# The shared expert moved out of the attention stage, its sums into the final merge: a two-layer transformer block on one core

## The chip, the cores and the metric

One core of a Trainium2 chip. The time is device microseconds of one execution, the median of several runs. The profiler gives one more execution, instruction by instruction; its span runs from the first to the last instruction.

## The reference

Four blocks on `x` (4 x 1024 tokens of 256, in all 4096 rows): an FFT-correlation cross attention, a mixture of 8 experts, and then the two that matter here:

```
x = x + tanh(g_xattn[1]) * L1_xattn(layernorm(x), ctx)         # 16 heads, 77 keys
x = x + tanh(g_ffn[1])   * L1_ffn(layernorm(x))
L1_ffn(t): logits = t @ gate_w.T;  top 4 of 32 experts, softmax weights, renormalised
           routed = sum over the 4 experts of w * (silu(t @ G_e) * (t @ U_e)) @ D_e
           shared = (silu(t @ Gs) * (t @ Us)) @ Ds              # hidden width 128, every token
           return routed + shared
```

## The kernel before

Tokens go in 32 tiles of 128; CHUNK is 512 tokens, so there are CHUNKS = 8. The kernel has four stages, each a `Block` of five instruction streams; at its end every engine drains and a barrier follows. The third and the fourth are of interest.

**Third stage, attention (L1527 on).** `steps_pipelined` runs 35 steps. In step n the engines work on the scores of tile n, the values of tile n-1, the routing of tile n-2 and the dispatch of tile n-3, in an order written out by hand:

- PE: prefix sums for the places (L1945 to L1947), scores (L1882 to L1884 on `wqk`), the shared expert's down product of tile n-3 (L1952), transposes of the normalised `rows` (L1957) and of `att` (L1922), the shared gate and up products (L1967) and the router logits (L1970) from `xbT`, then the output projection (L1882 to L1884 on `vwo`).
- ACT: exponentials of the heads in groups of 6, 6 and 4 (L1658), `xbT` out of PSUM (L1668), `attT_hi` (L1645 to L1648), `xa_hi` (L1635), a tanh for the shared silu (L1682), the router's exponentials (L1684).
- DVE: adds the attention result to the residual in `x` (L1781), layer norms, the maxima `mx` that ACT's exponentials wait for (L1722), `attT_lo` (L1737), the top-4 choice, the shared expert's `hid` and `actS` (L1845, L1850), the scaling of the heads (L1749), and `x += tanh(g) * shared` (L1816, semaphore `sd_added`).
- POOL: small steps of the layer norms, and per tile four indirect DMAs (L1621) that place the rows into the experts' slots in DRAM (`slots_d`).
- SP: loads, and once `sd_added` allows, each finished tile of `x` to the output (L1568).

**Fourth stage, experts (L2004 on).** `experts_pipelined` runs E1 + 2 = 34 steps over 32 experts of CAP = 256 slots. SP loads rows and weights, 8 experts ahead. In step s PE transposes the rows of expert s (L2091), multiplies gate and up of s-1 (L2100) and down of s-2 (L2109); ACT makes silu (L2049) and copies (L2054), DVE the product (L2065) and the weighted output `expert_out` (L2071). POOL adds it by two indirect DMAs an expert (L2031), even experts into the output (`result`), odd ones into `acc_d`; before an expert's it waits for those of the expert two before. At the end POOL adds `acc_d` to the output with four direct DMAs, DRAM to DRAM (L2039).

Of the kernel before, what the change touches and what calls it, by code (L numbers as in the profile page):

```python
# [15 lines left out]
P = 128  # L16
# [82 lines left out]
def build(nc, io):  # L99
    root = ExitStack()  # L100
    with root:
        def sem(name):
            return root.enter_context(nc.semaphore(name))
# [1336 lines left out]
        wd = sb("expert_down", [P, NB, D], at=late)  # L1440
        in4 = x_in
        base4 = [16 + 16 * len(range(j, BLOCKS, NX)) for j in range(NX)] + [16 + 32 * E0 // 2] * 2

        three = ExitStack()
        with three:
# [9 lines left out]
            sgu = sb("shared_gate_up", [P, KD, 2 * P], at=three)  # L1455
            sdn = sb("shared_down", [P, D], at=three)
# [6 lines left out]
            y0 = sb("first_expert_rows", [P, CT, K0, D], at=three)  # L1463

            ln = {}
            for s in "ab":
# [8 lines left out]
            xbT = sb("xbT", [P, 2, KD, P], at=three)  # L1475
# [18 lines left out]
            thg = sb("thg", [P, 2, P], at=three)  # L1494
            hid = sb("hid", [P, 2, P], at=three)
            actS = sb("actS", [P, 2, P], at=three)
# [11 lines left out]
            thg_ready, actS_ready, sd_mm, sd_added = (sem("thg_ready"), sem("actS_ready"),  # L1508
                                                             sem("sd_mm"), sem("sd_added"))
# [17 lines left out]
            with nc.Block() as block:  # L1527
                @block.sync
                def _(sp):
# [24 lines left out]
                    for n in range(TILES):  # L1554
# [12 lines left out]
                        sp.wait_ge(sd_added, n + 1)  # L1567
# [63 lines left out]
                def _(act):  # L1631
# [30 lines left out]
                    def step(n, par, scores, values, routes, dispatch):  # L1662
                        if scores:
                            exps(n, par, 0)
                        if routes:
                            act.wait_ge(b_T, n - 1)
                            want(act, r_mm, n - 3)
                            act.activation(xbT[:, par, :, :].rearrange("p k t -> p (k t)"), bank[:, 6, 0:D], ACT.Copy)\  # L1668
                               .then_inc(b_xT, 1)
# [9 lines left out]
                        if routes:  # L1679
                            act.wait_ge(r_out, n - 1)  # L1680
                            want(act, actS_ready, n - 3)
                            act.activation(thg[:, par, :], bank[:, 7, 0:P], ACT.Tanh, scale=0.5).then_inc(thg_ready, 1)  # L1682
# [5 lines left out]
                    steps_pipelined(first, step)  # L1688

                @block.vector  # L1690
                def _(dve):
# [79 lines left out]
                    def step(n, par, scores, values, routes, dispatch):  # L1771
# [42 lines left out]
                        if dispatch:  # L1814
# [23 lines left out]
                        if routes:  # L1838
# [4 lines left out]
                            dve.wait_ge(thg_ready, r + 1)  # L1843
# [321 lines left out]
```

## Time and profile before

| | |
|---|---|
| median of 3 runs | 1163.88 us (1161.33 to 1164.81) |
| the profiled execution | 1165.31 us, its span 1163.6 us |
| PE, DVE, ACT, POOL busy | 921, 647, 464, 531 us |
| attention stage, tiles in step | about 607 to 953 us |
| barrier ahead of the experts | 989.6 us |
| experts' scatters | 1003.3 to 1136.4 us |
| merge and end | 1136.9 to 1163.6 us |

Busy times are sums over the span, and the stages have different limits, so the stretches are read one by one. In the profile L12 is line 12 of the kernel; PE is TensorE's matmuls, PEld its weight loads, DVE VectorE, ACT ScalarE, POOL GpSimd, SP SyncE. A releaser in square brackets names what ended an idle time.

### The profile page before, as it was taken

What the parts mean: (1) busy time and instruction counts of PE and PEld (TensorE: products, weight loads), DVE (VectorE), ACT (ScalarE), POOL (GpSimd) and SP (SyncE); (2) the same over time, 40 slices, a digit from 0 to 9 for tenths busy, and PEclk for the clock granted to TensorE, in tenths of its full rate; (3) what the DMA queues carried; (4) which work ended last, traced back from release to release, by engine and by line L of the source; (5) the groups of instructions that cost most, each with busy time, mean ns of one, the idle gap of its engine ahead of it and who ended that gap; (6) DMA issues with size and microseconds to landing.
All of it is one profiled execution on the core that took longest, in us unless ns stands there. A gap on an engine that the chain in (4) does not pass through costs nothing. (4 is left out here: it accounts for less than half of the span.)

```text
span 1163.6 us, 19225 instructions
## 1 busy us (share of the span) xinstructions
PE 921.2 (79%) x5657; PEld 781.3 (67%) x5657; DVE 647.4 (56%) x2295; ACT 463.9 (40%) x1745; POOL 531.2 (46%) x588
## 2 busy tenths in 40 slices
PE   5997737999999688888169999999999983898800
PEld 3653426878887587777158888888888872787600
DVE  3504025666766556565258888888888872343300
ACT  1314532233322155544146565656666650232200
POOL 2300021455555436555435654545454543367881
PEclk8978976888988699999589999999999996899955
DMA  9514760678776877666597931531333000799867
GB/s 307 184 57 135 218 196 20 145 222 215 225 220 193 216 217 242 221 214 216 174 186 149 250 100 52 191 105 52 109 101 123 11 15 9 218 282 237 134 70 149
DMA packets 156665, 185.56 MB, mean 159 GB/s; under 512 B 15908, under 2 KB 136890, under 8 KB 156563
## 3 DMA queue, kind: packets, MB, share of 16 engines
q1 hardware_dynamic: 108722, 117.67, 34.8%
q0 software_dynamic: 30656, 46.46, 18.0%
q10 hardware_dynamic: 17184, 20.19, 5.1%
q8 instruction: 48, 0.79, 0.3%
q14 instruction: 55, 0.44, 0.1%
HBM read 96.19 MB, written 103.63 MB: 172 GB/s over the span
## 5 line engine op out<-in xcount | busy, mean ns | idle before, releaser
L1658 ACT ACTIVATE att<-bank,mx 128x77 f32<-128x77 f32 x512 | 159.9, 349 | 120.3 <-DVE mx L1722 120.3
L1621 POOL DMA_INDIRECT slots_d<-rows,place x128 | 128.3, 1002 | 76.6 <-DVE place L1810 45.7
L1658 ACT ACTIVATION_READ_ACCUMULATOR att<-bank,mx 128x1 f32 x512 | 118.2, 231 | 0.0
L916 POOL DMA_INDIRECT y_d<-rows,targets x78 | 79.4, 1018 | 70.9 <-DVE rows L1260 47.4
L1882 PE MATMUL bank<-vwo_hi,attT_hi 128*128 128x256 f32 x320 | 93.3, 291 | 0.0
L1883 PE MATMUL bank<-vwo_lo,attT_hi 128*128 128x256 f32 x320 | 90.3, 282 | 0.0
L1884 PE MATMUL bank<-vwo_hi,attT_lo 128*128 128x256 f32 x320 | 90.2, 282 | 0.0
L1737 DVE TENSOR_TENSOR attT_lo<-bank,attT_hi 128x512 fp32r<-128x512 f32 (+2 forms) x128 | 58.5, 480 | 50.4 <-ACT attT_hi L1648 22.7
L1882 PE MATMUL bank<-wqk_hi,xa_hi 128*128 128x462 f32 (+1 forms) x192 | 71.2, 371 | 7.6 <-DVE xa_lo L1727 7.6
L1282 PE MATMUL bank<-wd_hi,act_hi 128*128 128x256 f32 (+1 forms) x206 | 70.1, 340 | 1.1 <-POOL act_lo L877 1.1
L883 POOL DMA_INDIRECT slots_d<-rows,place x64 | 63.7, 995 | 15.8 <-issue 15.7
L1884 PE MATMUL bank<-wqk_hi,xa_lo 128*128 128x462 f32 (+1 forms) x192 | 67.7, 353 | 0.0
L1883 PE MATMUL bank<-wqk_lo,xa_hi 128*128 128x462 f32 (+1 forms) x192 | 67.7, 353 | 0.0
L2031 POOL DMA_INDIRECT result<-expert_out,target_rows x32 | 49.7, 1554 | 33.1 <-DVE expert_out L2071 19.2
L1284 PE MATMUL bank<-wd_hi,act_lo 128*128 128x256 f32 (+1 forms) x206 | 64.2, 312 | 0.0
L1283 PE MATMUL bank<-wd_lo,act_hi 128*128 128x256 f32 (+1 forms) x206 | 64.1, 311 | 0.0
L2100 PE MATMUL bank<-expert_rowsT,expert_gate_up 128*128 128x256 f32 x256 | 62.6, 389 | 0.5 <-ACT expert_rowsT L2054 0.5
L1282 PE MATMUL bank<-x_hi,wgu_hi 128*128 128x512 f32 x128 | 55.1, 430 | 8.7 <-DVE prod L1132 5.2
L1883 PEld LDWEIGHTS bank<-vwo_lo,attT_hi 128*128 128x128 f32 x320 | 61.0, 191 | 0.0
L1882 PEld LDWEIGHTS bank<-vwo_hi,attT_hi 128*128 128x128 f32 x320 | 60.9, 190 | 0.0
L877 POOL TENSOR_TENSOR act_lo<-prod,act_hi 128x512 fp32r<-128x512 f32 x32 | 43.0, 1344 | 39.0 <-ACT act_hi L947 38.8
L1884 PEld LDWEIGHTS bank<-vwo_hi,attT_lo 128*128 128x128 f32 x320 | 60.7, 190 | 0.0
(302 smaller groups left out, 2725.1 us busy)
## 6 DMA issues: line engine op xcount, KB each, us to landing
expert_gate_up<-in_wgu SPq DMA_DIRECT2D x40, 256.0 KB
rows<-slots_d SPq DMA_DIRECT2D x39, 260.0 KB
slots_d<-zrow SPq DMA_DIRECT2D x8, 1168.0 KB
expert_rows<-slots_d SPq DMA_DIRECT2D x32, 292.0 KB
x_res<-y_d POOLq DMA_DIRECT2D x14, 512.0 KB, 12.3
expert_down<-in_wd SPq DMA_DIRECT2D x40, 128.0 KB
wqk_d<-wqk SPq DMA_DIRECT2D x32, 154.0 KB, 3.1
vwo_d<-vwo SPq DMA_DIRECT2D x16, 308.0 KB
```

The source lines that it names most:

```text
L883: pool.indirect_dma_start(slots0_d, bass.IndirectOffsetOnAxis(ap=place0[:, c % 3, i:i + 1], axis=0), rows_of(c)[:, i, :], None, bounds_che ...
L916: pool.indirect_dma_start(y0_d, bass.IndirectOffsetOnAxis(ap=tgt0[:, s % NY0, b:b + 1], axis=0), y_rows(s, b), None, bounds_check=T * K0 - ...
L1282: pe.matmul(to, a_hi, b_hi, start=start, stop=False)
L1283: pe.matmul(to, a_hi, b_lo, start=False, stop=False)
L1284: return pe.matmul(to, a_lo, b_hi, start=False, stop=stop)
L1621: pool.indirect_dma_start(slots_d, bass.IndirectOffsetOnAxis(ap=place[:, 1 - par, k:k + 1], axis=0), rows[:, 1 - par, :], None, bounds_che ...
L1658: last = act.activation(att[:, par, h * S:(h + 1) * S], bank[:, a, i * S:(i + 1) * S], ACT.Exp, scale=-1.0, bias=mx[:, par, h:h + 1], accu ...
L1737: last = dve.tensor_tensor(attT_lo[0:p1, cols], bank[0:p1, 3 + g % 2, at:at + w * P], attT_hi[0:p1, cols].bitcast(F32), ALU.subtract)
L1882: pe.matmul(to, a_hi, b_hi, start=start, stop=False)
L1883: pe.matmul(to, a_hi, b_lo, start=False, stop=False)
L1884: return pe.matmul(to, a_lo, b_hi, start=False, stop=stop)
L2100: last = pe.matmul(bank[:, 2 + q, half * CAP:(half + 1) * CAP], wgu[:, m, k, half * P:(half + 1) * P], xgT[:, q, k, :], start=k == 0, stop ...
```

## The change

The layer 1 shared expert leaves the attention steps. `xbT` now holds all 4096 tokens, feature-major (32 KB a partition; the first expert rows `y0` use its last part before that is written). The shared expert runs on chunks of 512 tokens: gate and up as four matmuls of 512 columns, silu on ACT, the product on DVE, down as four matmuls of 256 columns, then DVE writes tanh(g) times the result over the chunk of `x`, once that has been stored. Three chunks run at the end of the third stage, behind the last step; the other five between the experts: up, silu and product behind steps 4, 9, 14, 19 and 24, down and output one step later. The output stores wait for the attention's addition (`av_added`).

The even experts now go to `acc_d` and the odd ones to the output. The four DRAM-to-DRAM adds are gone. Once the even experts have landed, SP reads `acc_d` back in 8 parts of 512 tokens into two buffers; DVE adds each to the chunk of `x`; POOL adds that chunk to the output with an accumulating DMA, one a chunk, behind the odd experts' scatters.

```diff
+        def shared_up_job(pe, c):
+            at = shared_banks(c)
+            if c > EARLY_SHARED:
+                pe.wait_ge(sh_out, SH + c)
+            for half in range(2):
+                for k in range(KD):
+                    last = pe.matmul(bank[:, at + half, :], sgu[:, k, half * P:(half + 1) * P],
+                                     xbT[:, k, c * CHUNK:(c + 1) * CHUNK], start=k == 0, stop=k == KD - 1)
+            last.then_inc(sh_mm, 1)
+        def shared_silu_job(act, c):
+            act.wait_ge(sh_mm, c + 1)
+            want(act, sh_hid, c)
+            act.activation(shS[:], bank[:, shared_banks(c), :], ACT.Silu).then_inc(sh_silu, 1)
+        def shared_hidden_job(dve, c):
+            dve.wait_ge(sh_silu, c + 1)
+            want(dve, sh_down, c)
+            dve.tensor_tensor(actS[:], shS[:], bank[:, shared_banks(c) + 1, :], ALU.mult).then_inc(sh_hid, 1)
+        def shared_down_job(pe, c):
+            at = shared_banks(c)
+            pe.wait_ge(sh_hid, c + 1)
+            for t in range(CT):
+                last = pe.matmul(bank[:, at + t // 2, (t % 2) * D:(t % 2 + 1) * D], actS[:, t * P:(t + 1) * P], sdn[:],
+                                 start=True, stop=True)
+            last.then_inc(sh_down, 1)
+        def shared_out_job(dve, c):
+            at = shared_banks(c)
+            dve.wait_ge(sh_down, c + 1)
+            dve.tensor_scalar(x[:, c * CT:(c + 1) * CT, :], bank[:, at:at + 2, :].rearrange("p a (t n) -> p (a t) n", n=D),
+                              tg[:, 3:4], None, ALU.mult).then_inc(sh_out, 1)
...
 attention, sync:
-                        sp.wait_ge(sd_added, n + 1)
+                        sp.wait_ge(av_added, n + 1)
 attention, scalar:
-                            act.activation(thg[:, par, :], bank[:, 7, 0:P], ACT.Tanh, scale=0.5).then_inc(thg_ready, 1)
...
+                    for c in range(EARLY_SHARED):
+                        shared_silu_job(act, c)
 attention, vector:
-                            dve.wait_ge(sd_mm, m + 1)
-                            dve.scalar_tensor_tensor(tile(m), bank[:, 5, D:2 * D], tg[:, 3:4], tile(m), ALU.mult, ALU.add)\
-                               .then_inc(sd_added, 1)
...
-                            half = chain.mark(dve.scalar_tensor_tensor(hid[:, par, :], thg[:, par, :], 1.0, bank[:, 7, 0:P],
-                                                                       ALU.add, ALU.mult))
...
-                            dve.scalar_tensor_tensor(actS[:, par, :], hid[:, par, :], 0.5, bank[:, 7, P:2 * P],
-                                                     ALU.mult, ALU.mult).then_inc(actS_ready, 1)
...
+                    for c in range(EARLY_SHARED):
+                        shared_hidden_job(dve, c)
+                    dve.wait_ge(out_stored, 16 * TILES)
+                    for c in range(EARLY_SHARED):
+                        shared_out_job(dve, c)
 attention, tensor:
-                            pe.matmul(bank[:, 5, D:2 * D], actS[:, mp, :], sdn[:], start=True, stop=True).then_inc(sd_mm, 1)
...
-                            for half in range(2):
-                                for k in range(KD):
-                                    last = pe.matmul(bank[:, 7, half * P:(half + 1) * P], sgu[:, k, half * P:(half + 1) * P],
-                                                     xbT[:, par, k, :], start=k == 0, stop=k == KD - 1)
...
+                    for c in range(EARLY_SHARED):
+                        shared_up_job(pe, c)
+                    for c in range(EARLY_SHARED):
+                        shared_down_job(pe, c)
 experts:
+            def rows_part(sums, q):
+                return sums[0:T, :].rearrange("(n p) d -> p n d", p=P)[:, q * CT:(q + 1) * CT, :]
+            def shared_at(s, phase):
+                c = EARLY_SHARED + (s - 4) // 5
+                return c if s >= 4 and (s - 4) % 5 == phase and c < CHUNKS else None
...
+                    sp.wait_ge(added4[0], 16 * BLK * (E1 // 2))
+                    for q in range(CHUNKS):
+                        want(sp, summed, q - 1)
+                        sp.dma_start(other[:, q % 2, :, :], rows_part(acc_d, q)).then_inc(other_in[q % 2], 16)
...
-                        total = (out, acc_d)[e % 2]
+                        total = (acc_d, out)[e % 2]
...
-                    for odd in range(2):
-                        pool.wait_ge(added4[odd], 16 * BLK * (E1 // 2))
-                    for q in range(4):
-                        part = slice(q * T // 4, (q + 1) * T // 4)
-                        pool.dma_start(out[part, :], acc_d[part, :], accum_op=ALU.add,
-                                       max_dma_last_dim=4096).then_inc(merged, 16)
+                    pool.wait_ge(added4[1], 16 * BLK * (E1 // 2))
+                    for q in range(CHUNKS):
+                        pool.wait_ge(summed, q + 1)
+                        pool.dma_start(rows_part(out, q), x[:, q * CT:(q + 1) * CT, :], accum_op=ALU.add).then_inc(merged, 16)
...
+                    for q in range(CHUNKS):
+                        dve.wait_ge(other_in[q % 2], 16 * (q // 2 + 1))
+                        dve.wait_ge(sh_out, SH + q + 1)
+                        dve.tensor_tensor(x[:, q * CT:(q + 1) * CT, :], x[:, q * CT:(q + 1) * CT, :], other[:, q % 2, :, :], ALU.add)\
+                           .then_inc(summed, 1)
```

## Rows read from the trace of the kernel before

**Rows 1.** Stretches: length; PE, PEld, DVE, ACT, POOL busy (count); clock, DMA share, GB/s.
```profile
861.72:873.19 11.47, 10.68 (x79) 9.70 (x78) 9.75 (x42) 7.30 (x40) 5.75 (x8) 1.00 0.06 16
1020.00:1040.00 20.00, 20.00 (x106) 17.64 (x106) 8.91 (x27) 5.24 (x12) 12.71 (x9) 1.00 1.09 291
```

**Rows 2.** Waits from 700 to 950 us: us in total, times, the longest.
```profile
ACT att L1658 <- DVE mx L1722: 78.1, 22, 3.6
DVE attT_lo L1737 <- ACT attT_hi L1648: 15.8, 13, 1.6
```

**Rows 3.** Timeline of one attention step: start, us, engine, line, operation.
```profile
863.82 0.33 ACT L1658 ACTIVATE att<-bank,mx 128x77 f32<-128x77 f32 x1 [3.56 <-DVE mx L1722]
...
868.66 0.37 ACT L1647 ACTIVATE attT_hi<-bank 128x128 fp32r<-128x128 f32 x1
...
866.10 1.16 PE L1967 MATMUL bank<-xbT,shared_gate_up 128*128 128x128 f32 x8 [0.35 <-ACT xbT L1668]
...
870.09 0.06 DVE L1841 MEMSET t<- 128x4 f32 x1
870.20 0.09 DVE L1842 MATCH_VALUE_LOAD tk<-t,lg 128x8 f32 x1
870.27 0.18 DVE L1842 MATCH_REPLACE8 tk<-t,lg 128x32 f32<-128x32 f32 x1
...
870.68 0.29 DVE L1850 SCALAR_TENSOR_TENSOR actS<-hid,bank 128x128 f32<-128x128 f32 x1
870.89 0.17 DVE L1853 TENSOR_TENSOR cum<-cum,mselb 128x32 bf16<-128x32 bf16 x1
...
871.34 1.12 DVE L1749 TENSOR_TENSOR att<-att,den 128x924 f32<-128x924 f32 x1
```

**Rows 4.** Timeline of PE at the end of the attention stage.
```profile
967.35 2.07 PE L1967 MATMUL bank<-xbT,shared_gate_up 128*128 128x128 f32 x8 [0.47 <-ACT xbT L1668]
```

**Rows 5.** The stage boundary: PE's last products, POOL's drain, the experts' first stretch.
```profile
971.74 0.20 PE L1945 MATMUL bank<-mselb,tri 128*128 128x32 bf16 x1 [1.62 <-DVE actS L1850]
...
L1527 POOLq DRAIN  x1: 9207/9207/9207, 980.2 to 980.2; - x1
...
992.50:997.10 4.60, 4.58 (x15) 3.67 (x16) 0.16 (x1) 1.88 (x2) 0.00 (x0) 0.50 0.94 312
```

**Rows 6.** The chain that ended last, early in the expert stage: start, us, what.
```profile
1004.94 1.73 PE bank L2100 x8
1006.67 0.86 PE bank L2109 x4
```

**Rows 7.** Timeline of the expert stage: DVE's output 4; POOL's experts 4, 6, 24.
```profile
1013.63 0.88 DVE L2071 TENSOR_SCALAR expert_out<-bank,expert_rows 128x256 f32<-128x256 f32 x2
...
1021.33 1.55 POOL L2031 DMA_INDIRECT result<-expert_out,target_rows  x1 [1.95 <-DVE expert_out L2071]
...
1030.49 1.55 POOL L2031 DMA_INDIRECT result<-expert_out,target_rows  x1 [2.02 <-DVE expert_out L2071]
...
1104.43 1.55 POOL L2031 DMA_INDIRECT result<-expert_out,target_rows  x1 [0.30 <-issue]
```

**Rows 8.** The end: chain, stretches of scatters and of the merge, POOL's last drain.
```profile
1132.61 3.76 DMA acc_d<-expert_out,target_rows
...
1136.95 3.77 POOL result L2039 x4
...
1120.00:1132.00 12.00, 0.00 (x0) 0.00 (x0) 0.00 (x0) 0.00 (x0) 10.17 (x7) 0.50 0.65 74
1142.00:1146.00 4.00, 0.00 (x0) 0.00 (x0) 0.00 (x0) 0.00 (x0) 0.00 (x0) 0.50 1.07 213
...
L2004 POOLq DRAIN  x1: 3243/3243/3243, 1160.1 to 1160.1; - x1
```

**Rows 9.** Stretches near the end of the attention stage, columns as in rows 1.
```profile
952.70:956.10 3.40, 1.18 (x6) 0.78 (x7) 2.67 (x12) 0.00 (x1) 0.80 (x2) 1.00 0.00 0
956.10:959.50 3.40, 3.40 (x19) 3.40 (x17) 1.38 (x2) 1.58 (x3) 2.46 (x3) 0.50 0.13 39
```

More of the change, by code:

```diff
@@ L1440, in build, with shared_banks @@
         wd = sb("expert_down", [P, NB, D], at=late)
+        xbT = sb("xbT", [P, KD, T], at=late)
+        sgu = sb("shared_gate_up", [P, KD, 2 * P], at=late)
+        sdn = sb("shared_down", [P, D], at=late)
+        shS = sb("shared_silu", [P, CHUNK], at=late)
+        actS = sb("shared_hidden", [P, CHUNK], at=late)
+        sh_mm, sh_silu, sh_hid, sh_down = sem("shared_mm"), sem("shared_silu_ready"), sem("shared_hid"), sem("shared_down_mm")
+        sh_out, SH = lg_out, CHUNKS
+        EARLY_SHARED = 3
         in4 = x_in
         base4 = [16 + 16 * len(range(j, BLOCKS, NX)) for j in range(NX)] + [16 + 32 * E0 // 2] * 2
+        def shared_banks(c):
+            return 2 * c if c < EARLY_SHARED else 6
+        def shared_up_job(pe, c):
[27 more added lines that the diff above has]
+                              tg[:, 3:4], None, ALU.mult).then_inc(sh_out, 1)
         three = ExitStack()
@@ L1462, in build @@
             outrow = sb("outrow", [P, TILES], I32, at=three)
-            y0 = sb("first_expert_rows", [P, CT, K0, D], at=three)
+            y0 = xbT[:, KD - 1, T - CT * K0 * D:].rearrange("p (n k d) -> p n k d", n=CT, k=K0)
             ln = {}
@@ L1474, in build @@
             rows = sb("rows", [P, 2, ROW], at=three)
-            xbT = sb("xbT", [P, 2, KD, P], at=three)
             att = sb("att", [P, 2, HS], at=three)
@@ L1666, in step @@
                             act.wait_ge(b_T, n - 1)
-                            want(act, r_mm, n - 3)
-                            act.activation(xbT[:, par, :, :].rearrange("p k t -> p (k t)"), bank[:, 6, 0:D], ACT.Copy)\
+                            act.activation(xbT[:, :, (n - 2) * P:(n - 1) * P], bank[:, 6, 0:D].rearrange("p (k t) -> p k t", k=KD),
+                                           ACT.Copy)\
                                .then_inc(b_xT, 1)
@@ L1964, in step @@
                             want(pe, pos_read, m + 1)
-                            for half in range(2):
-                                for k in range(KD):
-                                    last = pe.matmul(bank[:, 7, half * P:(half + 1) * P], sgu[:, k, half * P:(half + 1) * P],
-                                                     xbT[:, par, k, :], start=k == 0, stop=k == KD - 1)
                             for k in range(KD):
-                                last = pe.matmul(bank[:, 7, 256:256 + E1], xbT[:, par, k, :], wr1[:, k, :],
+                                last = pe.matmul(bank[:, 7, 256:256 + E1], xbT[:, k, r * P:(r + 1) * P], wr1[:, k, :],
                                                  start=k == 0, stop=k == KD - 1)
@@ L1993, in build @@
             y = sb("expert_out", [P, NY, BLK, D], at=four)
+            other = sb("other_sum", [P, 2, CT, D], at=four)
+            other_in = [sem("other_in0"), sem("other_in1")]
+            def rows_part(sums, q):
[3 more added lines that the diff above has]
+                return c if s >= 4 and (s - 4) % 5 == phase and c < CHUNKS else None
             added4, spare_ready, merged = [sem("even_added"), sem("odd_added")], sem("spare_ready"), sem("merged")
+            summed = sem("summed")
             g_T, g_xT, g_mm, g_silu, g_hid, g_down, g_y, targets = (
```

29 lines of the change are left out of this document (11 added, 18 removed).

## The prediction

> **What bounds the kernel now.** I read the busy table by stages first [rows 1], then the waits of the attention stage [rows 2], one of its steps on three engines [rows 3], and last the chain that ended last, from the stage boundary to the end [rows 5 to 8].
>
> In an attention step PE is busy for 10.7 of 11.47 us, which looks like a PE bound [rows 1]. The waits say otherwise: the long ones are ACT's exponentials on DVE's `mx` (3.6 us a step) and DVE's `attT_lo` on ACT's `attT_hi` (1.2 us); nobody there waits long for PE [rows 2]. One step shows the loop. DVE's `mx` starts ACT's exponentials at 863.82; ACT then runs without a break (6 heads, `xbT`, two evictions, 6 heads) to the last eviction at 868.66; DVE waits for that and is then packed until the next step [rows 3]. DVE -> ACT -> DVE closes the period of 11.47 us (most steps take that; some are stretched by a wait on a scatter). PE follows with little slack.
>
> The expert stage is POOL's: an expert takes it two scatters of 1.55 us, 1.86 us apart, so 3.71 us, while PE paces 3.03 us while nothing holds it [rows 6, 7]. From expert 4 at 1021.33 to the last one's end at 1134.2 POOL takes 112.8 us for 28 x 3.71 = 104 [rows 7, 8], the rest waiting for landings, while DMA is full [rows 1]. Then comes the merge, DMA alone: 4 MiB from 1136.95 to the last landing near 1160 [rows 8].
>
> **The change part by part.** My sum is against the profiled execution (1165.31 us, span 1163.6) and is carried over to the median, 1163.88.
>
> *Out of the attention step.* PE loses L1967 (0.99 us of issue, 1.16 busy [rows 3]) and L1952 (0.43). DVE loses `hid`, `actS` and L1816; ACT the tanh. Of these only `hid` and `actS` lie in the closed loop; L1816 stands ahead of a wait of DVE on ACT, and the tanh behind the last eviction. They don't give back their issue slots in full (0.19 and 0.21 us): `mselb` must still wait for the MATCH_REPLACE8 that ends at 870.45, `cum` for `mselb`. With 0.05 us for a semaphore on DVE (memset end 870.15 to the next at 870.20) `mselb` (0.18 us) starts at 870.50, ends at 870.68, and `cum` moves from 870.89 to 870.73 or so: 0.15 us a step [rows 3]. Bounds 0 and 0.40. I take 0.15 x 28 steps = -4.2 us (0 to -11). What is late next is the same loop, with PE's slack grown from 0.4 to some 1.8 us a step.
>
> *The end of the attention stage.* With no scores left the chain does run through PE: rows -> transposes -> `xbT` -> L1967 -> L1970 -> top 4 -> places. L1967 there runs at 1.2 GHz, 1.86 us from 967.35 to L1970 [rows 4]. One step earlier the same eight, at that clock too [rows 9], stand ahead of the last output projection; 1.2 us net, an estimate, since the projection then meets more of the slow clock. With 0.15 from `hid` and `actS`: -3.2 us (-2 to -4).
>
> *The gap.* PE's last place product starts at 971.74. POOL places four scatters, then its DRAIN takes 9.2 us, and the barrier opens near 989.5, 17.8 us later [rows 5]. Three chunks now run before that barrier. At full clock a group of 8 matmuls of 256 columns takes 1.73 us, so a chunk's 512-column gate/up takes 3.46 and its down product 2 x 0.86 = 1.73 [rows 6]: 5.19 us, three are 15.6. PE enters at 1.2 GHz; behind 992.52 that lasted 4.6 us [rows 5], so +2.3: PE ends 0.25 + 17.9 us behind its start. DVE's last output (1024 columns, nearest row 924 in 1.12 us [rows 3], so 1.2) and its end-of-block drain (0.5) follow: barrier at +19.9 against +17.8, **+2.2 us** (0 if the clock rises at once; +15 if it stays at 1.2 GHz: 31.2 us of PE work). The silu table load lies in ACT's idle time. The output stores now wait for L1781 instead of L1816, so they leave SP's queue earlier; the loads behind them too. PE then idles until the rows arrive, so I give it no warm start.
>
> *Between the experts.* Five chunks, 5.19 us each, all behind an expert's own work on PE, ACT and DVE. Output e=4 was ready at 1014.5, each later one 3.03 us on where nothing holds PE, plus the chunks so far: e=4 at 1014.5 + 5.2 = 1019.7, POOL took it at 1021.33; e=24 at 1014.5 + 20 x 3.03 + 26 = 1101.1, POOL took it at 1104.43 [rows 7]. So the cover holds with 2 to 5 us to spare, and a slower PE asks for its loads more slowly in the stretch where DMA is full [rows 1], which lets scatters land sooner. If POOL followed PE it would be at e=24 by 1102, 2.4 us early. I take -1 us (-3; +4 if each of the five inserts makes POOL wait 1 us, since POOL cannot win that back). DVE's own waits on a shared product (about 5 us in one step) delay only work that PE reaches later.
>
> *The merge.* Now the even sums are read into SBUF (SP, behind the last even scatter), added by DVE, and eight POOL DMAs add `x` into `out`. That is **more DMA work**: before, one pass of 4.19 MB that adds, in 4 KB pieces; now a plain read of 4.19 MB, and a pass that adds 4.19 MB in 1 KB pieces, since a row of `out` is 1 KB and a partition's four rows lie 128 KB apart. Prices at a full share of the engines: the 4 KB pass 213/1.07 = 199 GB/s [rows 8]; plain reads 312/0.94 = 332 GB/s [rows 5]. For 1 KB adds the scatters alone give 74/0.65 = 114 GB/s [rows 8]; out of the full stretch, 291 GB/s at share 1.09 with 58 GB/s of scatters (two experts in 9.16 us [rows 7], so 4.4 of 262 KB in 20 us) and the rest plain, I get 0.39 of share for 58, 149 GB/s [rows 1]. I take 149, since the merge keeps the engines full as that stretch did; ends 114 and 199. Work: 4.19/0.332 = 12.6 plus 4.19/0.149 = 28.1 = 40.7 us, over 1.09 = 37.3. The reads start 4 us earlier than the old merge: e=30's last scatter is issued at 1128.90 and lands 3.76 us later, as the last one does [rows 8], first packets at 1134. About 1.5 us pass with little to move, between the first reads and the first add that POOL may issue. End of packets 1134 + 37.3 + 1.5 = 1172.8, POOL's DRAIN from 1173.5, end 1176.9 against 1163.6: **+13.3 us** (+6.9 at 199 GB/s, +21 at 114). DVE's eight adds (1.2 us) and POOL's issues lie beside the DMAs, which take 4.7 us a chunk.
>
> The Trainium skill ("DMA: Bandwidth & Descriptors", section Specifications) puts line rate at pieces of 512 B and more, so 1 KB adds should be no dearer than 4 KB ones. By that rule the merge costs +6.9 instead of +13.3. The rows, with 114 to 149 against 199 GB/s, don't agree with it.
>
> *Sum:* -4.2 - 3.2 + 2.2 - 1 + 13.3 = **+7.1 us**: span 1170.7, the profiled execution 1172.4, the median **1171.0**.
>
> **The rivals.**
> 1. *Cheap adds.* 1 KB pieces cost what 4 KB pieces do (199 GB/s). Sum +0.7: 1164.6. For it: the same engines and the same payload. Against it: the scatter rows. If DVE also gives back its full slots (-11 instead of -4.2), -6.1: 1158.
> 2. *PE bounds the attention step after all.* Then 0.99 + 0.43 = 1.4 us x 28 steps return: -39.8 instead of -4.2, so 1135. For it: 93% busy. Against it: no long wait on PE [rows 2], and ACT and DVE close the loop alone [rows 3].
> 3. *The clock falls inside the attention stage.* PE gets three gaps a step now (before the `rows` transposes 0.5, before L1970 0.35, before the last transposes 0.8 us). It fell once in that stage, behind a stretch with PE busy for 1.18 of 3.40 us, and stayed at 1.2 GHz for 3.4 us [rows 9]. One such stretch a step costs PE 1.7 us, just its slack of 1.8; from there on the loop turns into PE's. At 0.3 us a step it is +8: 1179. The Trainium skill ("TensorE: Matmul & The Clock Gate", section A second HAM failure mode: psum-queue depth-cycling) tells that frequent short idles between groups of matmuls make the clock swing between its two levels.
> 4. *Slow end.* 1 KB adds at the 114 GB/s of the lone scatters, or the gap's chunks wholly at 1.2 GHz (+15 instead of +2.2): +15 to +20, so 1179 to 1184.
>
> **How the numbers follow.** Forecast 0.50, its own range 1164 to 1177, of which 0.10 lies within 0.3%. Rival 1: 0.23, of which 0.13 within and 0.09 faster, 0.01 slower. Rival 2: 0.07, faster. Rival 3: 0.10, slower. Rival 4: 0.10, slower. 0.3% is 3.5 us, about what a measurement of this kernel can tell from no change. Faster 0.16, same 0.23, slower 0.61. Range 1159 to 1183: it leaves out rival 2 and the outer ends of 1, 3 and 4.
>
> **What would show it.** Attention period 11.3 us with DVE still waiting on ACT's last eviction and a longer idle of PE before the `rows` transposes (right), or a period near 10.0 (rival 2), or half clock inside it (rival 3). The barrier 2 us later behind the last place product, set by DVE instead of POOL. POOL's last scatter within 4 us of 1132.6 plus what the stage starts earlier or later. From the last scatter's landing to the end some 40 instead of 27 us, DMA share at 1.0 and more, and a rate below 230 GB/s, reads included. The forecast is wrong above all if the share is full but the 1 KB adds pass at 199 GB/s, or if the attention stage shortens by more than 15 us.

## The result, and the profile after

The changed kernel took 1176.16 us (median of 4 runs, 1173.92 to 1180.54), the kernel before beside it 1162.61 us (4 runs, 1159.14 to 1164.81): ratio 1.0117, 95% interval 1.0074 to 1.0161, so 13.6 us slower. The prediction was 1171.0. The profiled execution took 1180.54 us with a span of 1178.7.

Both traces cut at the same points:

| stretch | before | after | after - before | predicted |
|---|---|---|---|---|
| start to the first addition of the attention (identical code up to the stage) | 607.1 | 611.2 | +4.1 | 0 |
| 30 attention steps | 345.9 | 340.35 | -5.6 | -4.2 |
| end: last step and on to the last place | 20.07 | 17.14 | -2.9 | -3.2 |
| last place to the barrier ahead of the experts | 16.5 | 20.5 | +4.0 | +2.2 |
| barrier to the last scatter's issue | 143.0 | 142.2 | -0.9 | -1 |
| last scatter's issue to the end | 31.0 | 47.3 | +16.3 | +13.3 |

The first line is no effect of the change: the barrier ahead of the attention stage stands between 562.4 and 574.1 us in the traces of this study, with the same code ahead of it, and from there to the first addition it takes 38.0 to 41.9 us in them, with the shared expert in the steps or without it. Without this line the change costs +10.9 us in this trace; the interval of the ratio is +8.6 to +18.7.

*The attention step.* Stretch of one step of the changed kernel, columns as in rows 1:

```profile
861.60:872.90 11.30, 10.72 (x77) 10.07 (x76) 9.10 (x37) 7.14 (x39) 5.73 (x8) 1.00 0.05 14
```

and its waits from 700 to 950 us (in total, times, the longest):

```profile
ACT att L1696 <- DVE mx L1759: 75.6, 22, 3.7
DVE attT_lo L1774 <- ACT attT_hi L1683: 15.6, 21, 1.2
DVE attT_lo L1774 <- ACT attT_hi L1686: 13.9, 12, 1.2
```

These are the waits of [rows 2] under new line numbers (L1696 was L1658, L1759 was L1722, L1774 was L1737). Without the shared expert the same two engines close the loop. The step is shorter by 0.19 us. Timeline of one step of the changed kernel:

```profile
857.23 0.48 DVE L1774 TENSOR_TENSOR attT_lo<-bank,attT_hi 128x128 fp32r<-128x128 f32 x2 [1.14 <-ACT attT_hi L1686]
...
858.33 0.18 DVE L1875 MATCH_REPLACE8 tk<-t,lg 128x32 f32<-128x32 f32 x1
...
858.55 0.18 DVE L1877 TENSOR_SCALAR mselb<-tk 128x32 bf16<-128x32 f32 x1
...
858.76 0.18 DVE L1879 TENSOR_TENSOR cum<-cum,mselb 128x32 bf16<-128x32 bf16 x1
```

`cum` now starts 0.43 us behind MATCH_REPLACE8, where it was 0.62 [rows 3]: that is the 0.19 us.

*The clock.* Before, it was 1.00 from the first addition to 953 us and fell only at the last tiles (at 956.1 [rows 9], and again at 966.4); now it falls six times before the last tiles, each time for one stretch like the second here (stretches of the changed kernel, columns as in rows 1):

```profile
783.60:787.00 3.40, 2.11 (x16) 1.59 (x14) 2.53 (x10) 3.36 (x18) 1.78 (x3) 1.00 0.04 13
787.00:790.40 3.40, 3.28 (x16) 3.26 (x17) 2.17 (x13) 2.63 (x17) 2.68 (x5) 0.51 0.19 72
790.40:793.80 3.40, 3.40 (x27) 3.23 (x27) 3.32 (x14) 1.12 (x8) 0.50 (x1) 0.98 0.11 44
967.60:971.30 3.70, 3.70 (x6) 1.61 (x6) 1.14 (x6) 0.58 (x1) 2.79 (x4) 0.50 0.03 0
```

Ahead of the fall PE was busy for 2.11 of 3.40 us; then it ran at 1.2 GHz. The last line is the first part of the gap, also at 1.2 GHz.

*The gap.* Timeline of the changed kernel at the stage boundary:

```profile
967.63 12.43 PE L1461 MATMUL bank<-xbT,shared_gate_up 128*128 128x512 f32 x24
...
979.90 1.89 PE L1479 MATMUL bank<-shared_down,shared_hidden 128*128 128x256 f32 x8
...
981.89 0.69 DVE L1473 TENSOR_TENSOR shared_hidden<-shared_silu,bank 128x512 f32<-128x512 f32 x1 [7.35 <-PE bank L1479]
982.64 1.99 PE L1479 MATMUL bank<-shared_down,shared_hidden 128*128 128x256 f32 x8 [0.85 <-DVE shared_hidden L1473]
...
985.34 3.66 DVE L1487 TENSOR_SCALAR x_res<-bank,tanh_gates 128x1024 f32<-128x1024 f32 x3
985.48 1.99 PE L1479 MATMUL bank<-shared_down,shared_hidden 128*128 128x256 f32 x8 [0.85 <-DVE shared_hidden L1473]
```

and the instructions of the stage's end (duration in ns three times, then the start):

```profile
L1565 POOLq DRAIN  x1: 9207/9207/9207, 976.1 to 976.1; - x1
...
L1565 DVEq DRAIN  x1: 1523/1523/1523, 987.5 to 987.5; - x1
...
L1565 DVEq EVENT_SEMAPHORE  x1: 21/21/21, 989.2 to 989.2; - x1
```

POOL is through at 985.3. DVE's last output ends at 989.0 and opens the barrier at 989.2. PE stands still twice for 0.85 us, because `shared_hidden` has one buffer: DVE may write the product of the next chunk only once the down product has read this one.

*The merge.* Timeline of the changed kernel behind the last scatter:

```profile
1131.37 1.55 POOL L2073 DMA_INDIRECT result<-expert_out,target_rows  x1 [0.30 <-issue]
1131.45 28.56 SPq L2062 DMA_DIRECT2D other_sum<-acc_d  x8
1137.08 1.23 DVE L2131 TENSOR_TENSOR x_res<-x_res,other_sum 128x1024 f32<-128x1024 f32 x1 [17.93 <-DMA other_sum<-acc_d]
...
1139.43 2.72 POOL L2080 DMA_DIRECT2D result<-x_res  x2 [6.51 <-DMA result<-expert_out,target_rows]
```

the chain that ended last:

```profile
1131.86 7.03 DMA other_sum<-acc_d
1138.92 1.24 DVE x_res L2131
1140.17 8.12 DMA other_sum<-acc_d
1148.31 1.24 DVE x_res L2131
1149.57 8.81 DMA other_sum<-acc_d
```

and stretches of it:

```profile
1134.00:1137.00 3.00, 0.00 (x0) 0.00 (x0) 0.00 (x0) 0.00 (x0) 0.00 (x0) 0.50 0.98 312
1137.00:1139.40 2.40, 0.00 (x0) 0.00 (x0) 1.71 (x2) 0.00 (x0) 0.00 (x0) 0.50 0.29 57
...
1150.00:1155.00 5.00, 0.00 (x0) 0.00 (x0) 1.23 (x1) 0.00 (x0) 1.72 (x2) 0.50 1.19 228
```

The first add leaves 8.1 us behind the last scatter's issue, where the old merge followed after 4.3 [rows 8]: the even sums' reads run beside that scatter, and it lands later. The late scatter is the smaller part of that: the first sum is ready only at 1138.3 (DVE's add, 1137.08 plus 1.23), and POOL waits 1.1 us more. Then the engines are full, at share 1.19 and 228 GB/s, and each read of the chain takes 7 to 9 us in turns with the adds.

### The profile page after: what moved, and what is told of

Same layout as the page of the kernel before. It is cut to its first block and busy times, and to the rows that moved or that the text cites. A ratio compares the mean times of both kernels' runs of the same rounds, so it can differ in the third digit from the quotient of the medians.

```text
span 1178.7 us, 18628 instructions
## 1 busy us (share of the span) xinstructions
PE 929.2 (79%) x5465; PEld 776.9 (66%) x5465; DVE 653.1 (55%) x2223; ACT 461.6 (39%) x1721; POOL 537.7 (46%) x592
## 5 line engine op out<-in xcount | busy, mean ns | idle before, releaser
L1696 ACT ACTIVATE att<-bank,mx 128x77 f32<-128x77 f32 x512 | 159.6, 349 | 118.3 <-DVE mx L1759 118.3
L1696 ACT ACTIVATION_READ_ACCUMULATOR att<-bank,mx 128x1 f32 x512 | 118.2, 231 | 0.0
L1913 PE MATMUL bank<-vwo_hi,attT_hi 128*128 128x256 f32 x320 | 97.4, 304 | 0.0
L1914 PE MATMUL bank<-vwo_lo,attT_hi 128*128 128x256 f32 x320 | 93.8, 293 | 0.0
L1915 PE MATMUL bank<-vwo_hi,attT_lo 128*128 128x256 f32 x320 | 93.3, 292 | 0.0
L1774 DVE TENSOR_TENSOR attT_lo<-bank,attT_hi 128x512 fp32r<-128x512 f32 (+2 forms) x128 | 58.6, 480 | 60.0 <-ACT attT_hi L1683 22.9
L1953 PE MATMUL bank<-ident,att 128*128 128x128 f32 x320 | 50.0, 289 | 27.4 <-DVE attT_lo L1774 25.0
L1913 PEld LDWEIGHTS bank<-vwo_hi,attT_hi 128*128 128x128 f32 x320 | 65.1, 204 | 0.0
L1914 PEld LDWEIGHTS bank<-vwo_lo,attT_hi 128*128 128x128 f32 x320 | 64.9, 203 | 0.0
L1915 PEld LDWEIGHTS bank<-vwo_hi,attT_lo 128*128 128x128 f32 x320 | 64.4, 201 | 0.0
L2073 POOL DMA_INDIRECT acc_d<-expert_out,target_rows x32 | 49.7, 1553 | 31.9 <-DVE expert_out L2113 14.4
## 6 DMA issues: line engine op xcount, KB each, us to landing
x_res<-y_d POOLq DMA_DIRECT2D x14, 512.0 KB, 12.6
```

The source lines that it names most:

```text
L1696: last = act.activation(att[:, par, h * S:(h + 1) * S], bank[:, a, i * S:(i + 1) * S], ACT.Exp, scale=-1.0, bias=mx[:, par, h:h + 1], accu ...
L1913: pe.matmul(to, a_hi, b_hi, start=start, stop=False)
L1914: pe.matmul(to, a_hi, b_lo, start=False, stop=False)
L1915: return pe.matmul(to, a_lo, b_hi, start=False, stop=stop)
L2073: pool.indirect_dma_start(total, bass.IndirectOffsetOnAxis(ap=target[:, e % NY, b:b + 1], axis=0), y[:, e % NY, b, :], None, bounds_check= ...
```

## The experiments

Each kernel of the first four ran beside a kernel before of 1168.16 us, e5 to e8 beside 1162.64, the last four beside 1162.0; ratios are to that. "Tail" is the time from the last scatter's issue to the end, 31.0 us before and 47.3 after. It repeats well: 31.0 to 31.1 in the traces of the five kernels with the old merge, 46.7 to 47.7 in the three with the new one unchanged (the changed kernel, e3, e8). So differences of more than about 1 us in it can be read from single traces.

**e1_merge_only.** The kernel before with the new merge alone; DVE copies the even sums:

```diff
-                        total = (out, acc_d)[e % 2]
+                        total = (acc_d, out)[e % 2]
...
-                        pool.dma_start(out[part, :], acc_d[part, :], accum_op=ALU.add,
-                                       max_dma_last_dim=4096).then_inc(merged, 16)
...
+                        pool.dma_start(rows_part(out, q), x[:, q * CT:(q + 1) * CT, :], accum_op=ALU.add).then_inc(merged, 16)
...
+                        dve.tensor_copy(x[:, q * CT:(q + 1) * CT, :], other[:, q % 2, :, :]).then_inc(summed, 1)
```

> The kernel before with only the merge changed: even experts into acc_d, odd ones into the output, acc_d read back into SBUF in 8 parts, copied by DVE over the chunk of x, and added to the output by 8 POOL DMAs in 1 KB pieces. The shared expert stays in the attention steps. Theory A (the slowdown is the merge: more DMA work, and the last scatter landing late beside the reads): from the issue of the last scatter to the end 47 us instead of 31, the whole kernel +15 to +17 us, more than the whole change costs. Rival B (the merge costs little by itself, the time goes to the gap and the inserts between the experts): within 4 us of before.

Measured: 1183.44 us, ratio 1.0128 (1.0084 to 1.0172), +15 us; tail 46.6. As expected: the merge alone makes the whole slow-down.

**e2_old_merge.** The changed kernel with the DRAM-to-DRAM merge of before (its four adds in the place of the eight, no reads of `acc_d`, no sums on DVE; the shared sums are missing from its output).

> The changed kernel with the old merge: acc_d added to the output by four DRAM-to-DRAM DMAs in 4 KB pieces. The shared sums are computed as in the changed kernel, but are left out of the output. So this is the attention, gap and expert part of the change alone. Theory A: attention -5.5, end of attention -3, gap +4, experts about -1: faster than before by 4 to 7 us. Rival B: slower than before by 6 us or more.

Measured: 1165.02 us, ratio 0.998 (0.9951 to 1.0009); the tail is 31.0 again. Its chain ends as that of before does:

```profile
1125.01 3.84 DMA result<-expert_out,target_rows
1129.42 3.76 POOL result L2077 x4
```

So the move by itself brings 2 us (between -5.7 and +1.1, so it can't be told from nothing), less than the 4 to 7 expected and than the -5.4 of the table's four lines between the first and the last. In e2's own trace these four parts give -5.3, -2.3, +4.8 and -2.7, together -5.5.

**e3_early_two.** Two chunks in the gap, six between the experts:

```diff
-        EARLY_SHARED = 3
+        EARLY_SHARED = 2
```

> The changed kernel with two chunks of the shared expert ahead of the barrier and six between the experts. Theory A (in the changed kernel the barrier waits for DVE's last output, 4 us behind POOL's drain): the barrier is POOL's again, 4 us earlier, and the sixth insert is hidden behind POOL's scatters, so 3 to 4 us faster than the changed kernel, some 9 to 10 us slower than before. Rival (an insert costs POOL what it costs PE): the gain at the barrier, 4 us, is given back by the sixth insert, 5 us: no faster than the changed kernel.

Measured: 1175.58 us, ratio 1.0056 (1.0026 to 1.0087). At the boundary (end-of-stage instructions) POOL is the last again:

```profile
L1565 POOLq DRAIN  x1: 9207/9207/9207, 978.6 to 978.6; - x1
...
L1565 DVEq DRAIN  x1: 1317/1317/1317, 983.6 to 983.6; - x1
```

The barrier opens 16.7 us behind the last place instead of 20.5 (16.5 before), and the scatters still take 128.5 us (129.1). The third chunk is what the gap could not hide, and a sixth chunk between the experts costs nothing. The ratio is lower than that of the changed kernel (1.0117), by more than the 3.8 us of the barrier, though the two intervals overlap.

**e4_reordered.** A shared expert inside the steps, with the merge of before, but off the DVE-ACT loop: DVE makes `hid` and `actS` a step later, while it would wait for ACT, and PE multiplies gate and up behind the router product.

```diff
-                            dve.scalar_tensor_tensor(actS[:, par, :], hid[:, par, :], 0.5, bank[:, 7, P:2 * P],
...
+                            dve.wait_ge(thg_ready, m + 1)
...
+                            dve.scalar_tensor_tensor(actS[:, mp, :], hid[:, mp, :], 0.5, bank[:, 7, P:2 * P],
+                                                     ALU.mult, ALU.mult).then_inc(actS_ready, 1)
```

> The kernel before with its merge and its shared expert per tile, only in another order: DVE computes hid and actS of a tile one step later, ahead of its wait for ACT, adds the shared sum in its second wait, and PE does the router product ahead of the shared gate and up product, which comes behind the last output projection once no scores are left. No DMA and no matmul is added or left out. If the loop over DVE and ACT sets the step (theory A), the step goes from 11.46 to 11.28 us and the end of the attention stage shortens by 2 to 3 us, with the old merge kept: 6 to 9 us faster than before. If PE sets the step (rival), whose work is the same, it stays at 11.46 us or grows.

Measured: 1178.88 us, ratio 1.0103 (1.0064 to 1.0142); most steps took 12.1 us. A miss. Waits from 700 to 950 us:

```profile
ACT thg L1684 <- remote: 28.6, 17, 2.0
```

and the timeline of one step:

```profile
805.90 1.16 PE L1987 MATMUL bank<-xbT,shared_gate_up 128*128 128x128 f32 x8
...
808.96 0.28 ACT L1684 ACTIVATE thg<-bank 128x128 f32<-128x128 f32 x1 [1.73 <-remote]
```

The tanh stood ahead of ACT's last exponentials and waited 1.7 us a step for the semaphore of gate and up (`gu_mm`), which PE now makes later: a new wait inside the loop. The profile names no releaser ("remote"), and the last of these matmuls is shown as over at 807.06, 1.9 us before the tanh starts. The ends of matmuls are modelled in the profile; why the semaphore came so late stays open.

**e5_late_tanh.** The same with ACT's tanh behind the step's last exponentials.

```diff
-                            act.activation(thg[:, par, :], bank[:, 7, 0:P], ACT.Tanh, scale=0.5).then_inc(thg_ready, 1)
                         if scores:
                             exps(n, par, 2)
+                        if routes:
+                            half_silu()
```

> The reordered kernel of e4 with one more move: ACT's tanh stands behind the last group of exponentials instead of ahead of the router's exponential. In e4 ACT waited up to 2.0 us there for PE's gate and up product, which now comes late in the step, and with it the loop: 12.1 us a step in most steps, though the steps without that wait took 11.27. If the loop over DVE and ACT sets the step (theory A), taking the wait out of ACT's order gives 11.28 us in nearly all steps, and with the shorter end the kernel is 6 to 9 us faster than before. If PE's order of work sets it (rival: PE has its gate and up product ahead of the output projection now, and the scores come later), it stays near 12 us and the kernel is slower than before by 10 us.

Measured: 1163.19 us, ratio 0.9994 (0.9965 to 1.0024). The step came out as expected, the whole time did not. Most steps take 11.27 to 11.37 us, with all of PE's gate and up products still in them; four took over 12. From the last addition of the attention to the last place it took 10.3 us (9.4 before, 7.4 in the changed kernel), because the last place products waited for the tanh, and that for gate and up. Timeline of e5:

```profile
974.36 1.92 PE L1985 MATMUL bank<-xbT,shared_gate_up 128*128 128x128 f32 x8
...
976.31 0.28 ACT L1684 ACTIVATE thg<-bank 128x128 f32<-128x128 f32 x1 [0.58 <-PE bank L1985]
...
976.73 0.18 PE L1950 MATMUL bank<-mselb,tri 128*128 128x32 bf16 x1 [0.46 <-ACT thg L1684]
```

**e6_add_4k.** The changed kernel with adds in 4 KB pieces, reads still in 1 KB pieces (as in e11 and e12, the rows of its output are permuted):

```diff
+            def rows_flat(sums, q):
+                return sums[q * CHUNK:(q + 1) * CHUNK, :].rearrange("(p n) d -> p n d", n=CT)
-                        pool.dma_start(rows_part(out, q), x[:, q * CT:(q + 1) * CT, :], accum_op=ALU.add)
+                        pool.dma_start(rows_flat(out, q), x[:, q * CT:(q + 1) * CT, :], accum_op=ALU.add)
```

> The changed kernel with the eight adds of x into the output in 4 KB pieces: each partition's four rows go to four rows that lie together, so the rows of the output are permuted and not the reference's. The reads of acc_d keep their 1 KB pieces. Theory A1 (the piece size makes the adds dear: 28 us of full share against 21): from the last scatter's issue to the end 41 to 43 us instead of 47.3. Rival A2 (the second pass of traffic makes it, the piece size little): no less than 46 us.

Measured: 1180.78 us, tail 51.8. Longer than the changed kernel, which neither theory had. Timeline of e6:

```profile
1149.09 1.23 DVE L2134 TENSOR_TENSOR x_res<-x_res,other_sum 128x1024 f32<-128x1024 f32 x1 [9.96 <-DMA other_sum<-acc_d]
...
1150.61 0.86 POOL L2083 DMA_DIRECT2D result<-x_res  x1 [10.32 <-DVE x_res L2134]
```

The read behind that wait takes 13.3 us in its chain, and POOL has nothing to add for 10 us, twice. The mean share from the last scatter's issue on was 0.84, against 1.02 in the changed kernel.

**e7_reads_held.** The changed kernel, in which SP's reads wait for the odd scatters too:

```diff
                     sp.wait_ge(added4[0], 16 * BLK * (E1 // 2))
+                    sp.wait_ge(added4[1], 16 * BLK * (E1 // 2))
```

> The changed kernel with SP's reads of acc_d held until the odd experts' scatters have landed too. In the changed kernel the last scatter landed 7.5 us after its issue, with the reads beside it, and the adds waited for that. Held back, it should land 3.8 us after its issue, as before the change. If the head start of the reads was worth something (theory A), the end comes 2 to 4 us later, 49 to 51 us from the last scatter's issue. If the late landing cost as much as the head start gave (rival), it stays within 1 us of 47.3.

Measured: 1175.97 us, tail 49.1: 1.8 us longer, as the first theory had it. Its reads start 3.8 us behind the last scatter's issue, when that has landed, instead of 0.1. So a head start of 3.7 us is worth 1.8: the early reads slow the last scatter, and are still worth their place.

**e8_filler.** The changed kernel with the per-tile gate and up products of before back on PE, their result unused:

```diff
+                            for half in range(2):
+                                for k in range(KD):
+                                    pe.matmul(bank[:, 7, half * P:(half + 1) * P], sgu[:, k, half * P:(half + 1) * P],
+                                              xbT[:, k, r * P:(r + 1) * P], start=k == 0, stop=k == KD - 1)
```

> The changed kernel with the eight gate and up matmuls per tile put back into PE's attention steps, their result unused; nothing on ACT, DVE or a DMA comes back. Theory A (the loop over DVE and ACT sets the step; PE has slack): the regular step stays at 11.27 us though PE has 1 us more work, and the granted clock no longer falls in the stage (in the changed kernel it fell to 1.2 GHz six times, with steps of 11.4 to 11.5 there), so the stage is 1 to 3 us shorter than in the changed kernel. Rival (PE sets the step): steps of 11.5 us or more. The end of the stage gets its 3 us back.

Measured: 1176.63 us; nearly all steps take 11.29 us, and the clock doesn't fall before the last two tiles. Forty us of e8 (columns as in rows 1):

```profile
740.00:780.00 40.00, 37.27 (x272) 34.09 (x271) 32.39 (x130) 25.82 (x141) 20.64 (x29) 1.00 0.17 59
```

and of the changed kernel:

```profile
740.00:780.00 40.00, 35.72 (x249) 32.95 (x247) 31.41 (x131) 26.47 (x145) 21.77 (x30) 0.96 0.35 120
```

PE's own work is free there in both directions. The thirty steps took 339.25 us against 340.35, so the six falls of the clock cost 1 to 2 us (around a fall two steps take 11.36 and 11.50 us, 0.3 more than two of 11.28). With the same attention code it fell eight or nine times in e2, e3, e6, e10 and e11, and their thirty steps took 340.3 to 341.1 us. From the last addition to the last place it was 9.1 us instead of 7.4, so gate and up do stand in the chain at the end.

**e9_late_up.** e5 with gate and up of tiles 30 and 31 behind the place products, in banks 0 and 1:

```diff
+            def gu_bank(r):
+                return max(7 * (r < TILES - 2), r - (TILES - 2))
-                            pe.wait_ge(thg_ready, m + 1)
+                            if n <= TILES:
+                                pe.wait_ge(thg_ready, m + 1)
...
+                        if n > TILES:
+                            shared_up(m, mp)
```

> Built on e5_late_tanh: a shared expert inside the attention steps, the merge of before; in the last two steps the gate and up products of tiles 30 and 31 go behind the place products, into PSUM banks that the scores have left free, and the place products no longer wait for the tanh. The theory (the end of the attention stage is a chain through PE and ACT, in which gate, up and tanh stand; the steps are DVE's and ACT's loop): steps of 11.3 us as in e5, and from the last addition of the attention to the last place some 7.4 us (as in the changed kernel) instead of 9.4 (before) and 10.3 (e5). Steps 30 x 0.18 = 5.4 us and the end 2 us: ratio to the kernel before about 0.994, if the waits for output stores that stretched steps in e5 stay away. The rival (that chain is the layer norm, the router and the top 4 alone, gate and up stand beside it): 9.4 us or more, ratio 0.996 to 1.

Measured: 1162.45 us, ratio 0.9995 (0.996 to 1.0029). Timeline of e9:

```profile
967.98 0.42 DVE L1788 TENSOR_TENSOR x_res<-x_res,bank 128x256 f32<-128x256 f32 x1 [1.43 <-PE bank L1892]
...
975.79 0.17 DVE L1817 CAST place<-slot 128x4 int32<-128x4 f32 x1
```

From the last addition to the last place it is 7.8 us, as expected. The steps gave nothing all the same, and the ratio misses the 0.994 forecast: six of them took 11.9 to 12.9 us, 6 us over the others together. Waits of e9 from 607 to 968 us:

```profile
DVE rows L1760 <- DMA slots_d<-rows,place: 7.6, 6, 1.9
```

It is the wait for a tile's placing scatters before its `rows` buffer is written again, 3.8 us in the kernel before and 2.3 in the changed one over about the same stretch. It accounts for part of the 6 us. Why those scatters land later in e5 and e9 wasn't tried.

**e10_adds_1k, e11_adds_4k, e12_both_4k.** The merge taken apart: e10 has the adds alone in 1 KB pieces, e11 the adds alone in 4 KB pieces, e12 reads and adds both in 4 KB pieces.

The edit of e10, whose output lacks the even experts' sums (e11 has e6's besides):

```diff
-                        sp.dma_start(other[:, q % 2, :, :], rows_part(acc_d, q)).then_inc(other_in[q % 2], 16)
...
-                        dve.wait_ge(other_in[q % 2], 16 * (q // 2 + 1))
...
-                        dve.tensor_tensor(x[:, q * CT:(q + 1) * CT, :], x[:, q * CT:(q + 1) * CT, :], other[:, q % 2, :, :], ALU.add)\
-                           .then_inc(summed, 1)
+                        dve.tensor_copy(other[:, q % 2, q % CT, q:q + 1], x[:, q * CT, 0:1]).then_inc(summed, 1)
```

and that of e12, beside e6's:

```diff
-                        sp.dma_start(other[:, q % 2, :, :], rows_part(acc_d, q)).then_inc(other_in[q % 2], 16)
+                        sp.dma_start(other[:, q % 2, :, :], rows_flat(acc_d, q)).then_inc(other_in[q % 2], 16)
```

> The changed kernel without the reads of acc_d and without DVE's additions: the eight accumulating DMAs of 0.5 MB, in pieces of 1 KB, run alone; the even experts' sums are missing from the output. It prices the adds. If a 1 KB add costs more than a 4 KB one, as my sum had it (149 GB/s at a full share of 1, and 114 by the lone scatters): 4.19 MB at 1.09 x 149 = 162 GB/s, 26 us of packets, 34 at 114 GB/s. If it costs the same as the 4 KB pass of before (213 GB/s at share 1.07): 20 us. Last scatter's issue to the end 3.8 us of landing, the packets and 4 to 5 us: about 34 (or 42) against 28 us.

> As e10_adds_1k, with pieces of 4 KB (four rows of the output are taken from one partition, so the output's rows are permuted besides). If piece size is what counts: 4 to 12 us shorter than e10, packets in 20 us or less. If it doesn't count: within 1 us of e10. If it is the source in SBUF that counts against a source in DRAM: both alike, and both off the 20 us of the merge of before.

> The changed kernel with the reads of acc_d and the adds both in pieces of 4 KB (the output's rows are permuted). e6_add_4k, with the adds alone at 4 KB, was longer than the changed kernel (51.8 against 47.3 us from the last scatter's issue to the end), with idle DMA while DVE waited for reads. If that came from reads in 1 KB pieces that take turns with adds in 4 KB pieces, equal pieces bring the turns back: 43 to 47 us and no idle stretch. If 4 KB adds hold up the reads whatever their pieces: again 50 us or more with the same idle stretches.

Measured: 1165.88, 1160.07 and 1173.29 us, one execution each. Stretches of e10:

```profile
1145.00:1150.00 5.00, 0.00 (x0) 0.00 (x0) 0.00 (x0) 0.00 (x0) 0.08 (x1) 0.50 1.23 193
1150.00:1155.00 5.00, 0.00 (x0) 0.00 (x0) 0.00 (x0) 0.00 (x0) 0.00 (x0) 0.50 1.24 196
```

and of e11:

```profile
1140.00:1145.00 5.00, 0.00 (x0) 0.00 (x0) 0.00 (x0) 0.00 (x0) 0.00 (x0) 0.50 1.07 211
1145.00:1150.00 5.00, 0.00 (x0) 0.00 (x0) 0.00 (x0) 0.00 (x0) 0.00 (x0) 0.50 1.06 211
```

| | last scatter's issue to POOL's drain | mean share in it | tail |
|---|---|---|---|
| before (DRAM to DRAM, 4 KB) | 27.5 | 0.88 | 31.0 |
| e11, adds alone, 4 KB | 28.3 | 0.87 | 32.1 |
| e10, adds alone, 1 KB | 29.8 | 1.00 | 33.6 |
| e12, reads and adds, 4 KB | 38.5 | 0.95 | 42.3 |
| after, reads and adds, 1 KB | 43.5 | 1.02 | 47.3 |
| e6, reads 1 KB, adds 4 KB | 48.0 | 0.84 | 51.8 |

A source in SBUF costs nearly what one in DRAM does (e11 against before). Adds in 1 KB pieces take more of the engines (196/1.24 = 158 GB/s at a full share, against 211/1.07 = 197), but the share rises, so alone they last 1.5 us longer only: between the two forecasts for e11, which were 4 to 12 us and less than 1, and little more than what two traces of one kernel differ by. The reads of `acc_d`, which the old merge didn't need, are the main cost: 43.5 - 29.8 = 13.7 us in 1 KB pieces, 38.5 - 28.3 = 10.2 in 4 KB pieces. e12 came out where its first theory had it, a little below even (42.3, and no wait of 10 us for a read), so what made e6 slow is reads in small pieces beside adds in large ones; how the engines take turns between the two was not looked into. Even the best piece size leaves the new merge 11 us behind the old one.

## Why the prediction came out as it did

*What bounds the attention step.* Right. The period fell by 0.19 us instead of 0.15, over 30 steps instead of 28, so -5.6 for -4.2. Rival 2 is out: e8 puts PE's work back and the step stays at 11.29, e5 keeps it all and has 11.27.

*The end of the stage.* Right: -2.9 for -3.2. From the last addition to the last place it was 9.4 us before and 7.4 after; e8 puts gate and up back and has 9.1, e9 takes them off the chain and has 7.8.

*The gap.* The mechanism was right (DVE's last output sets the barrier), the size off: +4.0 for +2.2. The term that failed is "three are 15.6", PE's chunks back to back. PE took 19.8 us from 967.63 to 987.47: 15.6 of work, 1.9 for the 3.7 us at 1.2 GHz (2.3 were estimated), 1.7 of waiting for the single `shared_hidden` buffer, and 0.6 in small things. That wait is in the code of the change (`want(dve, sh_down, c)`), and I had not walked through it; no run has a second buffer.

*Between the experts.* The cover held: POOL took expert 24 at 1103.55, 101.3 us behind its first scatter, as before (1104.43 less 1003.3, 101.1), and e3 shows that a sixth chunk is hidden too. But the size, -0.9 for -1, is luck. I had it from scatters that land sooner, and the 64 scatters took 129.1 us for 129.3, where the other traces have 126.9 to 129.5. Of the gain 0.7 us lies ahead of the first scatter, 13.0 us behind the barrier instead of 13.7. There PE reaches 2.4 GHz 6.1 us behind the barrier instead of 7.5 [rows 5], the warm start that I had not given it (stretches of the changed kernel, columns as in rows 1):

```profile
991.90:995.30 3.40, 3.16 (x11) 2.58 (x12) 0.16 (x1) 0.60 (x1) 0.00 (x0) 0.50 0.91 300
995.30:997.10 1.80, 1.76 (x10) 1.31 (x9) 0.03 (x1) 0.44 (x2) 0.00 (x0) 1.00 1.08 384
```

All nine kernels with chunks in the gap have 13.0 to 13.4 us there, the five without 13.7 to 14.4.

*The merge.* The mechanism was right, its size 3 us short. From the last scatter's issue to POOL's drain I had 40.9 us, the trace has 43.5, and the drain itself takes 3.57 us instead of 3.24. The adds by themselves came out as taken: 28.1 at share 1.09, 25.8 us; e10 has 25.8 between the first add at 1134.53 and the drain at 1160.3. Behind that stand two small errors that cancel: the mean share there is 1.06 (up to 1.24 inside) and not 1.09, and 1.06 x 25.8 = 27.3 us of full share is a little under the 28.1. The term that was too small is the reads, 12.6 us of full share by the 332 GB/s of the plain reads ahead. The shares of the table have 1.02 x 43.5 = 44.4 with them and 29.8 without (e10), so 14.6. In time they add 13.7 us. I had 11.6, and took a head start off that in full; e7 shows that it is worth only half (1.8 of 3.7 us). The idle time of 1.5 us was about right: a stretch of 2.4 us at share 0.29. Half of it is DVE's first sum, to 1138.3, while both read buffers are full, and half is the late scatter, 1.1 us.

By the rule of the Trainium skill ("DMA: Bandwidth & Descriptors", section Specifications), line rate from 512 B on, e10 and e11 should agree. In the time of the adds alone they nearly do (29.8 and 28.3 us), in the engines' share they don't (1.00 x 29.8 = 29.8 against 0.87 x 28.3 = 24.6 us), and beside another stream the difference shows: 43.5 against 38.5.

*Rival 1, cheap adds.* For the adds alone it is nearly true: their 1 KB pieces cost 1.5 us more, where the forecast had 6.4 between the two prices. In the merge as a whole it is not: it forecast +6.9, and +16.3 came, since the reads cost more than the sum had, and small pieces on both sides cost 5.0 us (43.5 against e12's 38.5). *Rival 3, the clock.* It came, six times, as the Trainium skill ("TensorE: Matmul & The Clock Gate", section A second HAM failure mode: psum-queue depth-cycling) has it of short idles between groups of matmuls (e8, which fills PE's idle time, has no such fall); it cost 1 to 2 us and not 8: it came at one step in five here (one in three or four in e2, e3, e6, e10 and e11), not at each, and e8 shows how much slack PE has. *Rival 4*'s prices (114 GB/s, a gap wholly at 1.2 GHz) did not appear.

*What is left open.* The forecast was +7.1 us. The parts of this trace give +10.9: 3.8 more, with 3.0 from the merge, 1.8 from the gap and -1.4 from the steps. The medians give +13.6, with an interval that holds +10.9. The kernel before itself had medians from 1162.0 to 1168.2 us beside the kernels of this study, so the other 2.7 us can't be placed. And the shared expert rearranged inside the attention stage (e5, e9) should have given 5 to 7 us by its regular steps and its end, and gave nothing that can be measured.

## What to carry to other kernels

Work that is moved off a busy engine pays only what it took in the loop that closes the period: eight matmuls and a down product a tile, 1.4 us of PE's issue, were worth 0.19 us. To merge two accumulators, count every byte that touches DRAM: a read back into SBUF is a second pass, and here it cost 10 to 14 us, where the size of the pieces was worth 1.5 to 5. Give streams that take turns on the DMA engines equal pieces, and look at a helper's single buffers before you line its work up back to back.

## What the runs showed of the hardware

The busy share of the DMA engines has no fixed ceiling in these traces: up to 1.07 with adds in 4 KB pieces, 1.19 with reads and adds in 1 KB pieces, 1.24 with 1 KB adds alone. So a price in share alone (158 against 197 GB/s) overstates what dear packets cost in time (196 against 211 GB/s moved).

Plain reads in 1 KB pieces beside adds in 4 KB pieces took up to 13.3 us for 512 KB in the chain that ended last (e6), and up to 8.8 us beside adds in 1 KB pieces. With 4 KB pieces on both sides the longest in the chain of e12 was 7.9 us.

POOL's end-of-block drain took 9.207 us in every kernel of this study behind the 128 placing scatters, whatever ran beside it, and 3.24 or 3.57 us behind the experts' (3.57 with the new merge). It is the cover for anything put into this gap.
